# The last sublayer's experts over queues of 2048 rows, gathered and picked up by indirect DMA

**Profile.** One profiled execution on the slowest core, in us unless ns is written; L12 is line 12 of the kernel. 1 busy time (PEld: TensorE's weight loads), 2 busy tenths in 40 slices (PEclk: granted clock), 3 DMA queues, 4 the chain that ended last, 5 costly groups with the idle time before them and its releaser, 6 DMA issues. The chain is left out here.

```text
span 9036.9 us, 212004 instructions
## 1 busy us (share of the span) xinstructions
PE 7496.8 (83%) x78160; PEld 5071.9 (56%) x78160; DVE 5622.1 (62%) x13348; ACT 3956.7 (44%) x7827; POOL 1512.2 (17%) x3416
## 2 busy tenths in 40 slices
PE   1885999999999999343555879997999899979999
PEld 1443655555555556233434457775566577757776
DVE  6785766666666667799544876666455666651111
ACT  1342555555555555333222146664222566643333
POOL 1221333333333333211132010000000100000000
PEclk9996999999999999666677989998999899989999
DMA  1000000000000000000100000000000000000000
GB/s 35 1 0 15 3 3 3 3 3 3 3 3 3 3 3 2 8 0 0 37 5 1 4 10 2 2 2 6 7 5 2 10 2 2 2 6 5 5 5 19
DMA packets 49136, 51.60 MB, mean 6 GB/s; under 512 B 8404, under 2 KB 40279, under 8 KB 47959
## 3 DMA queue, kind: packets, MB, share of 16 engines
q1 hardware_dynamic: 48310, 40.19, 1.5%
HBM read 35.85 MB, written 4.33 MB: 4 GB/s over the span
## 5 line engine op out<-in xcount | busy, mean ns | idle before, releaser
L741 DVE TENSOR_REDUCE ga_max<-ps 128x8 f32<-128x1024 f32 (+1 forms) x1152 | 1348.5, 1212 | 329.3 <-PE ps L539 321.4
L684 ACT ACTIVATE nx_all<-ps 128x1024 f32<-128x1024 f32 (+1 forms) x1152 | 1123.2, 1021 | 608.4 <-PE ps L572 602.5
L1265 PEld LDWEIGHTS ps<-ex_w,ex_hid 128*128 128x128 f32 x6656 | 861.6, 191 | 356.5 <-issue 342.3
L1242 PE MATMUL ps<-nxT_all,ex_w 128*128 (+1 forms) x1824 | 963.1, 613 | 96.0 <-DVE ex_w L1317 96.0
L1115 DVE SCALAR_TENSOR_TENSOR x_all<-ps,ex_g,x_all 128x128 f32 (+1 forms) x1664 | 468.1, 344 | 765.7 <-PE ps L1265 740.0
L1265 PE MATMUL ps<-ex_w,ex_hid 128*128 128x128 f32 x6656 | 879.9, 276 | 1.0
L539 PE MATMUL ps<-ga_k,nx_all 32*128 32x128 f32 (+1 forms) x18432 | 699.7, 289 | 109.4 <-issue 88.3
L760 DVE TENSOR_TENSOR ga_turned<-ps,cols 128x512 bf16<-128x512 bf16 x576 | 398.5, 692 | 591.7 <-PE ps L546 591.7
L539 PEld LDWEIGHTS ps<-ga_k,nx_all 32*128 32x128 f32 x18432 | 590.1, 192 | 204.8 <-issue 161.8
L1305 ACT ACTIVATE ex_hid<-ps,ex_w 128x512 f32<-128x512 f32 x576 | 395.8, 687 | 682.2 <-PE ps L1242 682.2
L561 PE MATMUL ps<-nx_all,ga_k 32*128 32x512 f32 (+1 forms) x4608 | 668.6, 650 | 3.9 <-DVE ga_max L741 3.0
(11 more groups left out here) (334 smaller groups left out, 12849.7 us busy)
## 6 DMA issues: line engine op xcount, KB each, us to landing
cv_h<-conv_rows SPq DMA_DIRECT2D x8, 1024.0 KB, 5.7
wa_w<-in_a_w SPq DMA_DIRECT2D x2, 2048.0 KB
ex_w_next<-in_m_w SPq DMA_DIRECT2D x16, 256.0 KB
out<-x_all SPq DMA_DIRECT2D x4, 1024.0 KB, 9.3
ex_w_next<-in_m_w SPq DMA_DIRECT2D x24, 128.0 KB
ctxT<-in_ctxT SPq DMA_DIRECT2D x1, 2880.0 KB
gr_diag<-in_m_rows_diag SPq DMA_DIRECT2D x2, 1024.0 KB
ga_w<-in_m_w SPq DMA_DIRECT2D x1, 2048.0 KB
```

The lines of the kernel that those rows point to most:

```text
L684: act.activation(pT[0:nk, s % 2, 8 * half:8 * half + 8, :].rearrange("p h n -> p (h n)"), k.ps[0:nk, at:at + 2, :].rearrange("p a n -> p ( ...
L741: dve.tensor_reduce(negmax[:, s % 2, 8 * half:8 * half + 8].rearrange("p (a h) -> p a h", a=2), k.ps[:, SS + 2 * half:SS + 2 * half + 2, 0 ...
L1242: pe.matmul(k.ps[:, n % 2, :], w1[:, m * P:(m + 1) * P], x, start=True, stop=True).then_inc(g_ps.sem, 1)
L1265: mm = pe.matmul(k.ps[:, 4 + u, tok], hid[:, u, m, tok], w2[:, m, :], start=gated and m == 0, stop=m == MC - 1)
```

**Starting point.**

| | before |
|---|---|
| median of 3 runs | 9059.34 us |
| lowest to highest | 9055.14 to 9065.56 us |
| the profiled execution's own time | 9038.68 us |
| its span | 9036.9 us |
| mean granted TensorE clock | 0.91 |
| PE busy | 7496.8 us, 83% |
| DVE busy | 5622.1 us, 62% |
| ACT busy | 3956.7 us, 44% |
| POOL busy | 1512.2 us, 17% |

**Reference program.**

```python
T = Bb * Ss                      # 8192 tokens
C = 2 * T // Ee                  # 2048 rows in an expert's queue
gates = softmax(tokens @ wg)
idx1, idx2 = # the two largest
g1, g2 = g1 / denom, g2 / denom
loc1 = cumsum(mask1, axis=0) - mask1
loc2 = cumsum(mask2, axis=0) - mask2 + sum(mask1, axis=0)
keep1, keep2 = (loc1_s < C), (loc2_s < C)
f1, f2 = idx1 * C + min(loc1_s, C - 1), idx2 * C + min(loc2_s, C - 1)
disp = zeros((Ee * C, Dd)).at[f1].add(tokens * keep1).at[f2].add(tokens * keep2)
h = gelu(einsum('ecd,edf->ecf', disp, w_gate))
eo = einsum('ecf,efd->ecd', h, w_down)
out = g1 * keep1 * eo[f1] + g2 * keep2 * eo[f2]
x = x + tanh(g_ffn[3]) * out
```

**Patch.** The experts of the last sublayer no longer run over all tokens. The normalised rows are kept in a DRAM tensor. `top_two_gates` makes for each token and choice a slot (expert times 2048 plus the place in the queue, or a spare row of zeros) and a share. `dispatched_experts` finds, for each of 32 blocks of 512 queue rows, which token stands in each row: VectorE marks which rows of the queue fall in each partition's stretch, TensorE looks up the ranks by products with these marks, and VectorE counts. GpSimd gathers the rows by indirect DMA, 128 rows of 512 bytes at a time, TensorE turns them, the two products and the Gelu follow, and the answers are stored to DRAM. When all are stored, GpSimd gathers each token's two answers, 128 rows at a time, and VectorE adds them with their shares; the output is stored in quarters. All weights of the eight experts are loaded at once, during `top_two_gates`. The block's work is written out 32 times and not looped.

The new tensors, signals and constants, the sums that give the ranks and the queues' bounds, and the waits at the start of `top_two_gates` are left out here.

```diff
+def send_ahead(k, sp):
+    sp.dma_start(k.answered[2 * B * P:, :], k.d["zeros"]).then_inc(k.rows_kept.sem, 16)
+    sp.dma_start(k.rows_dram.rearrange("(b s) c -> s b c", s=P), k.nx_all[:, :, :]).then_inc(k.rows_kept.sem, 16)
+    E = k.d["m3_w1"].shape[0]
+    half = k.nxT_all.shape[1] // 2
+    for n, w in enumerate((k.d["m3_w1"].rearrange("e p m -> p e m"), k.d["m3_w2"].rearrange("e p m c -> p e (m c)"))):
+        sp.dma_start(k.nxT_all[:, half * n:half * (n + 1)].rearrange("p (e m) -> p e m", e=E), w
+                     ).then_inc(k.weights_in.sem, 16)
...
+def dispatched_experts(k, out):
...
+    E, MC, C = 8, 4, 2 * B * P // 8
+    answered = k.answered
+    BLK = TG * P
+    NJ = C // BLK
+    NB = E * NJ
+    XS, YS, AHEAD = 4, 3, 4
+    w1 = k.nxT_all[:, 0:E * BLK].rearrange("p (e m) -> p e m", e=E)
+    w2 = k.nxT_all[:, E * BLK:2 * E * BLK].rearrange("p (e m) -> p e m", e=E)
+    free = k.nx_all[:, :, :].rearrange("p b c -> p (b c)")
+    hid = free[:, 0:2 * MC * BLK].rearrange("p (u m c) -> p u m c", u=2, m=MC)
+    y = free[:, 8 * BLK:(8 + YS) * BLK].rearrange("p (u c) -> p u c", u=YS)
+    xT = free[:, 11 * BLK:13 * BLK].rearrange("p (u c) -> p u c", u=2)
...
+        def block_of(dram, n):
+            return dram[BLK * n:BLK * (n + 1), :].rearrange("(p t) c -> p (t c)", t=TG)
+        with nc.Block() as block:
+            @block.sync
+            def _(sp):
+                sp.dma_start(upto[:, :], k.d["upto"]).then_inc(loaded.sem, 16)
+                sp.dma_start(before[:, :], k.d["before"]).then_inc(loaded.sem, 16)
+                sp.dma_start(number[:, :], k.d["m3_number"].partition_broadcast(P)).then_inc(loaded.sem, 16)
+                for n in range(NB):
+                    sp.wait_ge(y_in.sem, y_in.upto(n + 1))
+                    sp.dma_start(block_of(answered, n), y[:, n % YS, :]).then_inc(y_out[n % YS].sem, 16)
+                for q in range(4):
+                    s = slice(16 * q, 16 * q + 16)
+                    sp.wait_ge(added.sem, added.upto(2 * 4 * (q + 1)))
+                    sp.dma_start(out[s].rearrange("b s c -> s b c"), k.x_all[:, s, :]).then_inc(finished.sem, 16)
+                sp.wait_ge(finished.sem, finished.upto(4))
+            @block.gpsimd
+            def _(pool):
+                pool.wait_ge(k.rows_kept.sem, k.rows_kept.upto(2))
+                for n in range(NB):
+                    pool.wait_ge(found.sem, found.upto(n + 1))
+                    if n >= XS:
+                        pool.wait_ge(turned.sem, turned.upto(n - XS + 1))
+                    for t in range(TG):
+                        pool.indirect_dma_start(rows[:, n % XS, t * P:(t + 1) * P], None, k.rows_dram,
+                                                bass.IndirectOffsetOnAxis(ap=token[:, n, t:t + 1], axis=0)
+                                                ).then_inc(x_in[n % XS].sem, 16)
+                for s in range(YS):
+                    pool.wait_ge(y_out[s].sem, y_out[s].upto(len(range(s, NB, YS))))
+                for g in range(G):
+                    if g >= 2:
+                        pool.wait_ge(added.sem, added.upto(2 * (g - 1)))
+                    for t in range(TG):
+                        for i in range(2):
+                            s = TG * g + t
+                            pool.indirect_dma_start(answers[:, g % 2, t, i, :], None, answered,
+                                                    bass.IndirectOffsetOnAxis(ap=k.slot[:, i, s:s + 1], axis=0)
+                                                    ).then_inc(picked[g % 2].sem, 16)
+            @block.tensor
+            def _(pe):
+                def look_up(n):
+                    pe.wait_ge(marked.sem, marked.upto(n + 1))
+                    if n:
+                        pe.wait_ge(found.sem, found.upto(n))
+                    for t in range(TG):
+                        slots = mark[:, n % 2, t * P:(t + 1) * P]
+                        pe.matmul(k.ps[:, 1, t * P:(t + 1) * P], slots, ranks[:, n // NJ, :], start=True, stop=True)
+                        mm = pe.matmul(k.ps[:, 2, t:t + 1], slots, k.place[:, 25:26], start=True, stop=True)
+                    mm.then_inc(looked.sem, 1)
+                def turn(n):
+                    pe.wait_ge(x_in[n % XS].sem, x_in[n % XS].upto(TG * (n // XS + 1)))
+                    if n:
+                        pe.wait_ge(xT_in.sem, xT_in.upto(n))
+                    for t in range(TG):
+                        mm = pe.transpose(k.ps[:, 0, t * P:(t + 1) * P], rows[:, n % XS, t * P:(t + 1) * P],
+                                          k.ident[:, :])
+                    mm.then_inc(turned.sem, 1)
+                def hidden(n, m):
+                    i = MC * n + m
+                    if m == 0:
+                        pe.wait_ge(xT_in.sem, xT_in.upto(n + 1))
+                    if i >= 3:
+                        pe.wait_ge(h_in.sem, h_in.upto(i - 2))
+                    pe.matmul(k.ps[:, 3 + i % 3, :], w1[:, n // NJ, m * P:(m + 1) * P], xT[:, n % 2, :], start=True,
+                              stop=True).then_inc(h_ps.sem, 1)
+                def down(n, t):
+                    if t == 0:
+                        pe.wait_ge(h_in.sem, h_in.upto(MC * (n + 1)))
+                        if n >= 2:
+                            pe.wait_ge(y_in.sem, y_in.upto(n - 1))
+                    tok = slice(t * P, (t + 1) * P)
+                    for m in range(MC):
+                        mm = pe.matmul(k.ps[:, 6 + n % 2, tok], hid[:, n % 2, m, tok], w2[:, n // NJ, m * P:(m + 1) * P],
+                                       start=m == 0, stop=m == MC - 1)
+                    if t == TG - 1:
+                        mm.then_inc(y_ps.sem, 1)
...
+                for n in range(AHEAD):
+                    look_up(n)
+                pe.wait_ge(k.weights_in.sem, k.weights_in.upto(2))
+                turn(0)
+                for n in range(NB):
+                    if n + 1 < NB:
+                        turn(n + 1)
+                    for m in range(MC):
+                        hidden(n, m)
+                        if n:
+                            down(n - 1, m)
+                    if n + AHEAD < NB:
+                        look_up(n + AHEAD)
+                for t in range(TG):
+                    down(NB - 1, t)
...
+                        act.activation(hid[:, n % 2, m, :], k.ps[:, 3 + i % 3, :], ACT.Gelu).then_inc(h_in.sem, 1)
...
+                def mark_slots(n):
+                    e, c = n // NJ, slice(n % NJ * BLK, (n % NJ + 1) * BLK)
+                    if n >= 2:
+                        dve.wait_ge(looked.sem, looked.upto(n - 1))
+                    link(dve.tensor_scalar(under[:, n % 2], number[:, c], ends[:, e:e + 1], None, ALU.is_lt))
+                    dve.scalar_tensor_tensor(mark[:, n % 2], number[:, c], bases[:, e:e + 1], under[:, n % 2],
+                                             ALU.is_ge, ALU.mult).then_inc(marked.sem, 1)
+                def find(n):
+                    of = k.place[:, 9 + TG * (n % NJ):9 + TG * (n % NJ + 1)]
+                    dve.wait_ge(looked.sem, looked.upto(n + 1))
+                    link(dve.tensor_tensor(below[:, :, :], k.ps[:, 1, :].rearrange("p (t c) -> p t c", t=TG),
+                                           bc(of.unsqueeze(2), [P, TG, P]), ALU.is_le))
+                    link(dve.tensor_reduce(count[:, :], below[:, :, :], X, ALU.add))
+                    link(dve.tensor_tensor(count[:, :], count[:, :], k.ps[:, 2, 0:TG], ALU.add))
+                    dve.tensor_copy(token[:, n, :], count[:, :]).then_inc(found.sem, 1)
+                def take_rows(n):
+                    dve.wait_ge(turned.sem, turned.upto(n + 1))
+                    if n >= 2:
+                        dve.wait_ge(h_ps.sem, h_ps.upto(MC * (n - 1)))
+                    dve.tensor_copy(xT[:, n % 2, :], k.ps[:, 0, :]).then_inc(xT_in.sem, 1)
+                def take_answers(n):
+                    dve.wait_ge(y_ps.sem, y_ps.upto(n + 1))
+                    if n >= YS:
+                        dve.wait_ge(y_out[n % YS].sem, y_out[n % YS].upto(n // YS))
+                    dve.tensor_copy(y[:, n % YS, :], k.ps[:, 6 + n % 2, :]).then_inc(y_in.sem, 1)
...
+                take_rows(0)
+                for n in range(NB):
+                    if n + AHEAD < NB:
+                        mark_slots(n + AHEAD)
+                    if n + AHEAD - 1 < NB:
+                        find(n + AHEAD - 1)
+                    if n + 1 < NB:
+                        take_rows(n + 1)
+                    if n:
+                        take_answers(n - 1)
+                take_answers(NB - 1)
+                for g in range(G):
+                    dve.wait_ge(picked[g % 2].sem, picked[g % 2].upto(2 * TG * (g // 2 + 1)))
+                    for i in range(2):
+                        if i:
+                            dve.wait_ge(added.sem, added.upto(2 * g + 1))
+                        for t in range(TG):
```

(165 more changed lines are left out.)

**After the run.** Faster: a run takes 4.9% less time than it did.

| | before | after |
|---|---|---|
| median | 9057.24 us (4 runs) | 8616.36 us (4 runs) |
| lowest to highest | 9055.01 to 9065.56 us | 8613.72 to 8623.92 us |
| the profiled execution's own time | 9038.68 us | 8613.72 us |
| its span | 9036.9 us | 8611.5 us |
| mean granted TensorE clock | 0.91 | 0.893 |

The ratio is 0.9513 with a 95% interval of 0.9497 to 0.9529: 440.9 us less by the medians. The two profiled executions differ by 425.4 us only. From that point to the end it is 1044.3 us before and 605.4 us after, 438.9 us less, which agrees with the medians.

What follows compares the result with a forecast made beforehand. TensorE was taken to bound the kernel's end; new terms of 15 + 30 + 310 + 10 + 190 + 10 = 565 us replace 945 us, 380 us less, giving 8680 us, between 8590 and 8830 us.

Steps and rivals of the forecast that it cites:

- TensorE bounds the end: Dense experts, 8090.94 to 9018.83 us: TensorE at work 195.92 of 200 us, nothing hides the change, savings count in full.
- A block takes 9.7 us: Each of 32 blocks on TensorE: 7.25 us products, 1.8 us look-up and turning, 0.6 us one-column products and waits; 310 us.
- The row gathers hide under TensorE: In the blocks: the first 128 gathers, four a block, take 6 us and hide under TensorE's 9.7 us.
- GpSimd sets the pace of the pick-up: After the blocks, each token's two answers: 128 gathers issued by GpSimd at an estimated 1.5 us each, 190 us.
- A gather that costs GpSimd 3.5 us or more: Rival: both sets of 128 gathers run at GpSimd's pace, 900 us, time 9080 us; slower by over 0.2% had chance 0.04.
- 15 us ahead of the experts: Ahead of the blocks, in series: the kept copy of the rows and the slot arithmetic, 15 us.
- 30 us for ranks and first gathers: Start of the experts, in series: ranks, the first look-ups and the first gathers, 30 us.
- 10 us of drain: Between the blocks and the pick-up of answers, in series: the drain, 10 us.
- 10 us for the last store: End of kernel: the final store overlaps the additions but for its last quarter, 10 us, where 17 us were exposed before.
- The new terms: The changed last sublayer: 15 + 30 + 310 + 10 + 190 + 10 = 565 us.
- The old ones: What the change replaces in the last sublayer: 928 us of dense experts plus 17 us of exposed store, 945 us.

**Why the prediction was right, and which sizes were off.**

The prediction was 8680 us, between 8590 and 8830 us; 8616.36 us were measured, 26 us above the lower end. Its mechanism was right: TensorE set the pace of the blocks and GpSimd that of the pick-up. Its sum was too high by 64 us, and the size of a gather came near by luck.

The main cause of the measured 440.9 us is that TensorE, which bounds this sublayer, works through 32 blocks of 512 queue rows and no longer through 128 tiles of 512 tokens: from its first hidden product to its end it took 288.3 us and not 927.9 us, 639.6 us less. A series of new work gives 211 us back, of which 163.0 us are the pick-up of each token's two answers, paced by GpSimd at 1.25 us for each of 128 gathers; 10 us more are saved at the end. That leaves 438.9 us in the trace. The clock has no part in it, as the two stretches of products, before and after, show (us, busy us and instructions of PE, PEld, DVE, ACT and POOL, PEclk, DMA share, GB/s):

```profile
8091.00:9018.00 927.00, 912.72 (x5115) 654.19 (x5116) 169.45 (x643) 351.87 (x512) 0.00 (x0) 0.99 0.01 4
...
8148.00:8437.00 289.00, 289.00 (x1852) 226.49 (x1850) 118.74 (x233) 76.42 (x128) 109.52 (x116) 0.99 0.19 56
```

Point by point:

- *TensorE bounds the end, so what it saves is saved in full.* Right. In the blocks TensorE was busy 50.00 of 50 us at a granted clock of 1.00. With every product made twice the 32 blocks took 223 us more, which is 7.0 us a block, the products' own length.
- *A block takes 9.7 us: 4096 columns at the dense pace, 1.8 us for look-up and turning by their columns, 0.6 us for one-column products and waits; 310 us in all.* The total was 288.3 us; this term was too large by 22 us. Products took four steps of 1.75 us, 7.0 us. The dense loop's mean of 7.25 us holds what each change of expert cost there: 2.0 us with TensorE idle, and then five hidden products in 6.3 us (8208.16 to 8214.44 us), which take 0.86 us each elsewhere. Turning 512 columns took 0.5 us, not 0.9: a turn of 128 columns is one instruction in the trace and a float32 product of 128 columns is two (128 against 256 entries for 128 of each). The look-up took 1.7 us, where its columns give 0.9 us and its one-column products had a share of the 0.6 us: each product of one column took 0.22 us like one of 128, counted from weight load to weight load. Three weight loads of a look-up beside full blocks (start, us):

```profile
8301.36 0.30 PEld L1483 LDWEIGHTS ps<-place,de_mark 128*128 128x128 f32 x2
8301.58 0.30 PEld L1482 LDWEIGHTS ps<-de_ranks,de_mark 128*128 128x128 f32 x2
8301.80 0.30 PEld L1483 LDWEIGHTS ps<-place,de_mark 128*128 128x128 f32 x2
```

So a block with its look-up took 9.2 us. Four of the 32 look-ups are made ahead, in the start, and the mean was 9.0 us. With marks, look-up and counting left out for 28 blocks, the blocks were 48.8 us shorter. The Trainium skill says, in "TensorE: Matmul & The Clock Gate", section "Back-to-back issue gap", that in a stream of weight loads and matmuls the spacing is set by both; the trace agrees: both kinds of product load 128 columns of weights, and both took 0.11 us for each of their two pairs of instructions, whatever the columns of the product.
- *The row gathers hide under TensorE.* Right, with 5.0 us of gathers in a block of 9.0 us. With every row gathered twice a block took 10.00 us, which is eight gathers of 1.25 us, and the kernel 33 us more, where 128 gathers in series would be 160 us.
- *GpSimd sets the pace of the pick-up, at 1.5 us a gather, 190 us.* The pace was GpSimd's, the size 1.25 us: 0.94 us busy and 0.30 us to the next, 163.0 us with the last landing. This term, 27 us too large, is the largest miss of the sum. It was set from GpSimd's 1.10 us operation on a tile, which has nothing to do with a gather; that it lies close is luck. With as many plain transfers of the same size from SyncE, through the same buffers but of neighbouring rows, the pick-up took 71.1 us, and the kernel 93 us less.
- *A gather that costs GpSimd 3.5 us or more would make the kernel slower.* With 1.25 us it didn't come near. The Trainium skill gives, in "DMA: Bandwidth & Descriptors", section "Anatomy of one DMA — SWDGE (gpsimd) path", a fixed 2.0 us for one transfer from GpSimd plus its bytes, an estimate of 2.15 us for 64 KB, and puts most of the fixed part down to completion. The trace's median of 2.5 us from issue to landing is near that. As the transfers overlap, it is not the price of one in a row: the pace was 1.25 us.
- *In series: 15 us ahead of the experts, 30 us for ranks and first gathers, 10 us of drain, 10 us for the last store.* Measured 11.0, 37.9, 3.5 and 7.8 us. The start, 30 us for ranks, look-ups and first gathers, was too small by 8 us. It had no parts of its own, but two pieces stand out that it doesn't mention: a constant of 1 MB took 5.3 us to land, with TensorE waiting for it, and the granted clock stood at 0.50 (1.2 GHz) from 8100 to 8140 us, after TensorE had been busy 6.60 of 20 us, so that each look-up ahead took 3.4 us and not 1.7. What was taken for the drain was too large by about as much.

The new terms measured 511.5 us where 565 us were summed, 53.5 us less. The old ones measured 950.6 us where 945 us were taken, 5.6 us more: the dense kernel, too, spent 4.6 us between the gates and its first product, and 18.1 us at its end instead of 17. The remaining 5 us of the 64 are rounding, the difference between the two medians of the kernel before (9059.34 and 9057.24 us), and that between traces and medians.

**What to carry to other kernels.**

Where an engine is full and most of its work is multiplied by zero, sending only the chosen rows pays by the ratio of tiles, and the new transfers cost only where nothing runs beside them: here 128 gathers cost nothing visible and 128 others cost 163 us, at the same 1.25 us each. So price the part of the new path that has no partner, and look there next: this kernel picks up no answer before all are stored, and in that part TensorE is empty and VectorE busy a quarter of the time. For small products count instructions and weight loads and not columns; here a product of one column took as long as one of 128.

**What the runs showed of the hardware that was not expected.**

- GpSimd's gathers of 128 rows of 512 bytes are strikingly even, alike beside a full TensorE (mean 0.950 us busy) and alone (0.945 us), with 0.30 us to the next; with every row gathered twice they kept that pace.
- SyncE took 0.48 us for each plain transfer of 64 KB of neighbouring rows, where GpSimd's gather of as many bytes took 1.25 us, and such a transfer landed in a median 1.9 us against 2.5 us.
- Behind a quarter store of 1 MB in SyncE's queue the next group of eight such transfers came after 6.6 to 6.8 us and not after about 3.8 us, three times. SyncE's issue of one transfer took up to 1.94 us in this part, against a median of 0.43 us. Whether the queue or the DMA engines held them up is not shown.
- The last sublayer began between 7992.57 and 8024.08 us in six profiles of kernels with the same sublayers up to there. A change of some 20 us in such a kernel is to be read from its own stretch, not from two spans.
